# Two GNN layers: the first six node groups are gathered before the last two turns of edges are stored

### Which function is being tuned?

```python
# 6250 nodes x 128 features, 206250 edges sorted by dst
def _gcn_conv(x, src, dst, W, b):            # layer 1 and layer 2
    n = x.shape[0]
    h = x @ W.T
    loop = jnp.arange(n)
    src_a = jnp.concatenate([src, loop])
    dst_a = jnp.concatenate([dst, loop])
    deg = jax.ops.segment_sum(jnp.ones_like(dst_a, dtype=h.dtype), dst_a, num_segments=n)
    dinv = jnp.where(deg > 0, jax.lax.rsqrt(deg), 0.0)
    norm = dinv[src_a] * dinv[dst_a]
    out = jax.ops.segment_sum(h[src_a] * norm[:, None], dst_a, num_segments=n)
    return out + b

h = jax.nn.relu(_gcn_conv(x, src, dst, W1, b1))
x = _layernorm(x + _gcn_conv(h, src, dst, W2, b2), axis=-1)
# layer 3
pooled = jax.nn.relu((x[src] * edge_weight[:, None]) @ pool_w.T + pool_b)
aggregate = jnp.maximum(jax.ops.segment_max(pooled, dst, num_segments=n), 0.0)
out = jax.nn.relu(jnp.concatenate([x, aggregate], axis=-1) @ final_w.T + final_b)
x = _layernorm(x + out, axis=-1)
```

### Which lines change?

In the short way of layers 1 and 2 `gather_nodes` is replaced by `gather_early`, written out for the seven groups. Groups 0 to 5 wait for the stores of the first 29 turns (FT - LATE) and name only the rows of these turns as their source; the last group waits for all stores and names all rows. As the gather buffer is shared with the edge stage, group 0 also waits for half of the last turn's products of gathered rows and group 1 for all of them. The flag for the short way is now the product of two conditions, the second being that the last edge of the first 42 node tiles lies in the first 29 turns; TensorE transposes one more column for it, behind the two matmuls on the counts, and VectorE has one more small operation.

```diff
+LATE = 2
+                def gather_early():
+
+                    pool.wait_ge(stored[k][0], 32 * ((FT - LATE + 1) // 2))
+                    pool.wait_ge(stored[k][1], 32 * ((FT - LATE) // 2))
+                    for i in range(TURNS):
+                        h = i % 2
+                        if i < 2:
+                            pool.wait_ge(turned[k], (FT - 1) * UNITS + (2, UNITS)[i])
+                        till = (FT - LATE) * TC
+                        if i == TURNS - 1:
+                            till = FT * TC
+                            for b in range(2):
+                                pool.wait_ge(stored[k][b], 32 * ((FT + 1 - b) // 2))
+                        pool.wait_ge(node_win_ready, k * WINDOWS + i + 1)
+                        wait_alone(pool, agg_made, i + k * TURNS - 1)
+                        for j in range(TG):
+                            nc.gpsimd.indirect_dma_start(
+                                node_got[:, h, j, :], None, col_rows[k][0:till, :],
+                                bass.IndirectOffsetOnAxis(ap=node_win[:, h, j:j + 1], axis=0))\
+                              .then_inc(node_gathered[h], 16)
...
                     turn_pairs(pool, turn)
-                    for h in range(2):
-                        pool.wait_ge(stored[k][h], 32 * ((FT + 1 - h) // 2))
-                    gather_nodes(col_rows[k])
+                    gather_early()
...
-            pe.wait_ge(short_known, 1)
-            nc.tensor.matmul(bank_c[:, 1, P:P + 1], ones_row[:, :], short_f[:, :], start=True, stop=True)\
-              .then_inc(short_spread, 1)
-
             pe.wait_ge(count_done, 2)
             nc.tensor.matmul(bank_b[:, 0, 0:TILES], shift[:, :], count[:, 1:TILES + 1], start=True, stop=False)
             nc.tensor.matmul(bank_b[:, 0, 0:TILES], wrap[:, :], count[:, 0:TILES], start=False, stop=True)\
               .then_inc(shifted, 1)
+            at = (TURNS - 1) * TG
+            nc.tensor.transpose(bank_c[0:1, 1, 2 * P:3 * P], count[:, at:at + 1], ident[:, :]).then_inc(span_turned, 1)
+            pe.wait_ge(short_known, 1)
+            nc.tensor.matmul(bank_c[:, 1, P:P + 1], ones_row[:, :], short_f[:, :], start=True, stop=True)\
+              .then_inc(short_spread, 1)
...
-                dve.wait_ge(span_turned, 1)
+                dve.wait_ge(span_turned, 2)
                 step(nc.vector.tensor_reduce(spanr[:, :], bank_c[0:1, 1, 0:P], AX.X, ALU.max))
-                step(nc.vector.tensor_scalar(short_f[:, :], spanr[:, :], WIN - 0.5, None, ALU.is_lt))
+                step(nc.vector.tensor_scalar(early_f[:, :], bank_c[0:1, 1, 3 * P - 1:3 * P],
+                                             (FT - LATE) * TURN_CH * P + 0.5, None, ALU.is_lt))
+                step(nc.vector.scalar_tensor_tensor(out=short_f[:, :], in0=spanr[:, :], scalar=WIN - 0.5,
+                                                    in1=early_f[:, :], op0=ALU.is_lt, op1=ALU.mult))
                 nc.vector.tensor_copy(short_i[:, :], short_f[:, :]).then_inc(short_known, 1)
```

More of the change, by code:

```diff
@@ L174, in program @@
         short_f = sb("short_f", [1, 1])
+        early_f = sb("early_f", [1, 1])
         short_i = sb("short_i", [1, 1], I32)
@@ L469, in program @@
         flips += [("par", wraw, b, wt[:, b, :]) for b in range(5)]
-        SPAN_STEP, LOW_STEP, CELL_STEP, TILE_STEP, PREP = 4, 6, 9, 10, 14
+        SPAN_STEP, LOW_STEP, CELL_STEP, TILE_STEP, PREP = 4, 6, 9, 10, 15
         FLIPPED = len(flips)
```

### What does the profiler show before the change?

How to read it: one execution, slowest core, us unless ns; L and a number is a source line. 1 busy time by engine, 2 the same in 40 slices (tenths; PEclk the granted TensorE clock), 3 DMA queues, 4 the chain that set the end, 5 groups by cost and what they waited for, 6 DMA issues and landing times.

```text
span 3652.8 us, 79229 instructions
## 1 busy us (share of the span) xinstructions
PE 3125.6 (86%) x22125; PEld 2257.7 (62%) x22287; DVE 2233.2 (61%) x6414; ACT 1319.6 (36%) x3403; POOL 2528.7 (69%) x2661
## 2 busy tenths in 40 slices
PE   3399999997489999976899999998999999999983
PEld 1188888886488899965455555555555555555543
DVE  5688888885500000018677777777777777777767
ACT  5366666664200000004333333333333333333330
POOL 4566666664577777764777777777777777777765
PEclk9999999998699999988999999999999999999995
DMA  7355455555255555542455555555555555555552
GB/s 205 106 175 165 167 176 175 174 175 188 71 183 195 201 206 193 210 151 64 128 146 145 147 145 144 147 145 144 147 145 147 146 147 145 146 149 144 146 137 71
DMA packets 291048, 560.67 MB, mean 153 GB/s; under 512 B 65717, under 2 KB 178610, under 8 KB 282978
## 3 DMA queue, kind: packets, MB, share of 16 engines
q1 hardware_dynamic: 204082, 376.46, 31.2%
q0 software_dynamic: 86832, 182.82, 20.2%
HBM read 344.93 MB, written 214.10 MB: 153 GB/s over the span
## 4 chain that ended last, share of the span: by engine, by line
PE 63%; issue 10%; DMA 8%; DVE 7%; POOL 7%; ACT 3%; DVEq 1%; ACTq 0%; SPq 0%; POOLq 0%
PE bank_d L1143 23%; PE bank_a L1030 12%; PE bank_a L1005 9%; POOL got L720 6%; DMA got<-table,idx_win 6%; PE bank_d L1018 6%; PE bank_c L1052 4%; PE bank_b L1111 3%; PE bank_a L1119 2%; ACT got L880 2%; PE bank_c L1119 2%; DVE region L1485 1%; DMA region<-dst_rows,head_idx 1%; POOL got L710 1%; PE bank_b L1044 1%
## 5 line engine op out<-in xcount | busy, mean ns | idle before, releaser
L720 POOL DMA_INDIRECT got<-table,idx_win x1452 | 1376.6, 948 | 483.2 <-issue 367.1
L1143 PE MATMUL bank_d<-region 128*128 128x512 bf16 x5718 | 1337.9, 384 | 8.8 <-issue 0.4
L720 POOL DMA_INDIRECT got<-table,idx_turn x992 | 945.3, 953 | 459.4 <-issue 311.1
L1143 PEld LDWEIGHTS bank_d<-region 128*128 128x128 bf16 x5880 | 582.7, 99 | 632.3 <-issue 26.0
L1542 DVE TENSOR_SCALAR region<-bank_d 128x512 bf16<-128x512 bf16 x1960 | 705.2, 415 | 53.6 <-PE bank_d L1143 35.2
L880 ACT ACTIVATE got<-got,wgt_t 128x128 f32<-128x128 f32 x1452 | 463.8, 390 | 313.8 <-DMA got<-table,idx_win 312.5
L874 ACT COPY rows<-bank_b 128x512 f32<-128x512 f32 x403 | 236.2, 586 | 823.6 <-PE bank_b L1111 816.2
L1553 DVE TENSOR_TENSOR_SCAN scan<-mask,scan,bank_a 128x512 f32<-128x512 bf16 x241 | 308.4, 1279 | 191.2 <-PE bank_a L1119 191.0
L1485 DVE TENSOR_SCALAR region<-bank_d,cell_t 128x294 bf16<-128x294 bf16 x1116 | 404.5, 362 | 0.0
L1052 PE MATMUL bank_c<-region 128*128 128x294 bf16 x1116 | 326.7, 293 | 55.3 <-DVE region L1485 52.0
L1444 DVE TENSOR_TENSOR_SCAN scan<-region,scan,bank_d 128x96 f32<-128x96 bf16 x60 | 24.8, 414 | 551.2 <-PE bank_d L1018 549.1
(11 more groups left out here) (186 smaller groups left out, 3185.2 us busy)
## 6 DMA issues: line engine op xcount, KB each, us to landing
scan_rows<-rows SPq DMA_DIRECT2D x403, 256.0 KB
mask<-max_mask SPq DMA_DIRECT2D x363, 128.0 KB
kept_counts<-region SPq DMA_DIRECT2D x16, 2646.0 KB
region<-kept_counts SPq DMA_DIRECT2D x16, 2646.0 KB
kept_counts<-xin SPq DMA_DIRECT2D x15, 2646.0 KB
xin<-kept_counts SPq DMA_DIRECT2D x15, 2646.0 KB
got<-table,idx_win POOLq DMA_INDIRECT x1452
got<-table,idx_turn POOLq DMA_INDIRECT x992
```

The costliest lines, as they stand in the source:

```text
L720: nc.gpsimd.indirect_dma_start(got[:, s, c, :], None, table[k][:, :], bass.IndirectOffsetOnAxis(ap=window[:, c:c + 1], axis=0))\
L1143: a = nc.tensor.matmul(pick_bank, parts[:, n, t, :], hot_src[:, t % HOTS, :], start=(t == 0 and n == 0), stop=(t == TILES - 1 and n == 2))
```

### How long did it take before?

| what | value |
|---|---|
| median of 3 runs | 3655.92 us |
| the profiled execution | 3654.62 us |
| its span | 3652.8 us |
| its mean granted clock | 0.946 |
| PE busy | 3125.6 us (86%) |
| DVE busy | 2233.2 us (61%) |
| ACT busy | 1319.6 us (36%) |
| POOL busy | 2528.7 us (69%) |

### Did it help?

The kernel now needs 0.53% less time.

| | median | range | runs |
|---|---|---|---|
| before | 3658.24 us | 3654.46 to 3663.14 | 6 |
| after | 3639.24 us | 3637.47 to 3640.16 | 6 |

The ratio is 0.9947, with a 95% interval of 0.9934 to 0.9959: 19.0 us less. The two profiled executions are closer together: the one before took 3654.62 us and lies at the fast end of its runs, the one after took 3640.16 us and is the slowest of its own. (With the kernel before, the table has six runs; the prediction had three of them and their median, 3655.92 us.)

The account below looks back on a forecast made before the run. It took the kernel there as bound by a chain, last scan, turning back, all stores, then first gather, not a busy engine. 17 + 8 - 0.5 = about 24.5 us off 3655.92 gave 3631 us, range 3623 to 3641.

Parts of the forecast that it names:

- the two terms for the gathers: Node stages of layers 1 and 2: gathers starting once turn 28 is stored save 17 us and about 8 us.
- The term that failed: the flag: At the start of the kernel: the extra step of the flag costs under 0.5 us.
- Layer 1, 17 us forecast: Layer 1 node stage: first aggregation 22 us earlier, group 2 landing at 909 instead of 925.85, so 17 us stay.
- The terms that were too small: Layer 1, group 2: gathers run from 893 to 902 after the last scan ends at 891.0, and land at 909.
- Layer 2, 8 us forecast: Layer 2 node stage: gathers start at 1611, group 1 meets x's load, landing near 1633.5 instead of 1641.04, about 8 us.
- the pace as unchanged: Rest of both node stages: runs at its own pace and is only shifted.
- The rival: Counts and x loads keep their ends; layer 1 group 2, layer 2 group 1 only 6, 3 us earlier; 3647 us; no separate chance.

### Why was the prediction right, and where it missed?

- **Direction and range.** It forecast 24.5 us less, 3631 us within 3623 to 3641; the kernel took 3639.24 us, 19.0 us less and near the upper end of the range. The main cause is the one it named: VectorE no longer waits for the stores of the last turns and a gather behind them. In layer 1 that wait before the first aggregation was 21.93 us and is gone; the node stage went from 101.41 to 86.98 us. In layer 2 it went from 116.57 to 111.13 us. With the early gathers and the old flag the kernel took 3634.55 us beside 3657.73 before, 23.2 us less, near the 25 us of the two terms for the gathers, 17 for layer 1 and 8 for layer 2.
- **The term that failed: the flag.** The prediction gave it under 0.5 us, as an extra step at the start, and there it does cost little. It costs 5 us elsewhere: the edge stage of layer 1 took 761.75 us before and 766.77 us after, and 767.30 us with the flag alone and the gathers as before. What matters is that VectorE has one instruction more ahead of its loop. With the old flag and one idle VectorE comparison the stage took 767.13 us and the kernel 3641.17 us; without it 760.98 and 3634.55 us; with an idle TensorE transpose in its place 761.71 and 3634.68 us. In the slow loop one dense scan in each pass of two turns waits 0.72 us for its product, in the fast one 0.37 us, and 13 passes make 4.6 us. When layer 1 starts makes no difference: the loop is the fast one after a first gather at 128.59 and at 131.11 us. And the loop of layer 2 has no such wait: its last dense scan waits 0.44 us with the extra instruction and without. What inside VectorE makes the difference stays open. The Trainium skill, "Runtime: NRT & Kernel Launch", section "Instruction fetch mechanics", says that code comes in blocks of 256 instructions and that a taken branch out of the two blocks held forces a fetch; no run here shows whether a boundary of this kind lies behind the 0.35 us.
- **Layer 1, 17 us forecast, 14.4 in the trace.** The first aggregation came at once, as said, and group 2, whose gathers have to wait for the first aggregation, was held by the load of the kept counts, as said: used 9.3 us after the issue of its last gather. It came 15.3 us earlier behind the last scan than before, where 17 were forecast. The terms that were too small are two: group 2's gathers start 2.7 us behind the end of the last scan (896.66 to 899.39), as the aggregation and the copy of the indices stand between, and not 2; and its rows are used 8.3 us after the last gather instruction ended and not 7. Then the first table store, queued behind the counts (907.92), held the back step of the second group until 920.75, by 1.6 us. With the loads of the counts issued after the fifth table store group 2 was used 3.7 us after its last gather and the node stage took 82.38 us, another 4.6 us less: that is what this transfer still costs. The Trainium skill, "DMA: Bandwidth & Descriptors", section "Queues, rings and completion order", says that a DMA engine takes turns between the queues that have work for it, packet by packet. The trace agrees as far as it goes: the row gathers were slowed from 3.7 to 9.3 us and not stopped, while the store that stood behind the counts in the same queue took 12.8 us.
- **Layer 2, 8 us forecast, 5.4 in the trace.** The gathers started as early as said (1602.28, 4.3 us before the last scan), and group 1 was held by the load of x: used at 1625.27, 18.7 us after the scan, where it had been 25.4 us and 17.9 were forecast. That is 6.7 us, and at the third aggregation 7.9 us, near the 8. The rest was lost later in the stage, where the prediction took the pace as unchanged. In the fifth of the stage's seven steps, one for each group of node tiles, two groups of TensorE's matmuls for the next table ran at the lower of the two clock levels, and took 3.35 and 3.19 us in place of 1.82 and 1.73 us: of the 7.2 us by which the products of that step came earlier, 5.7 were left at the next. In the two kernels with the early gathers and without VectorE's extra instruction the stage took 106.97 and 107.02 us, 9.6 us less than before, in the three with it 111.1 us. Little of these 4 us reached the whole time, as the edge stage of layer 2 ahead of it was 3.5 us longer with the early gathers alone: both stages together took 734.1 us there and 734.8 us with the full change, against 740.5 us before. So in these profiles what the extra instruction costs the kernel is the 5 to 6 us of layer 1. With the full change but without the load of x the node stage took 102.66 us, and group 1 was used 12.8 us after the scan.
- **The rival.** It said that the loads would stand before the gathers until about where they ended before, that group 2 of layer 1 and group 1 of layer 2 would come only 6 and 3 us earlier, and that 3647 us would come out. They came 15.3 and 6.7 us earlier. The loads delay the gathers by 5.6 us in layer 1 and 5.9 us in layer 2, but the gathers that go out before the loads, groups 0 and 1 in layer 1 and group 0 in layer 2, escape them; therefore most of the gain stays.
- **Sum of the profiles:** 0.6 + 5.0 - 14.4 - 0.3 - 5.4 + 0.1 = -14.4 us. The medians say -19.0, since the profiled execution before was 3.6 us faster than its median and the one after 0.9 us slower.

The clock rows of the two kinds of kernel, at 1620 to 1700 us: first the early gathers alone, then the full change (PE, PEld, DVE, ACT and POOL busy us, granted clock, DMA share, GB/s).

```profile
1620.00:1700.00 80.00, 48.27 (x340) 43.96 (x341) 71.48 (x269) 38.95 (x49) 36.18 (x32) 0.86 0.27 75
```

```profile
1620.00:1700.00 80.00, 54.06 (x340) 49.40 (x339) 66.27 (x250) 36.07 (x45) 38.45 (x35) 0.77 0.27 75
```

About the same number of matmuls (x340) takes 54.06 us at a granted clock of 0.77 and 48.27 us at 0.86. The products of the fifth step, before and after the change:

```profile
1700.90 1.82 PE L1194 MATMUL bank_c<-wt,agg_t 128*128 128x128 f32 x14 [1.07 <-ACT agg_t L941]
1702.56 1.73 PE L1197 MATMUL bank_d<-wt,agg_t 128*128 128x128 f32 x14
```

```profile
1684.64 3.35 PE L1217 MATMUL bank_c<-wt,agg_t 128*128 128x128 f32 x14 [1.07 <-ACT agg_t L962]
1687.79 3.19 PE L1220 MATMUL bank_d<-wt,agg_t 128*128 128x128 f32 x14
```

The granted clock over them is 1.00 before the change (the level of 2.4 GHz) and 0.50 after it (1.2 GHz). Among the kernels with the early gathers and the load of x the stretch from 1620 to 1700 us shows 0.77, 0.77 and 0.78 with the extra VectorE instruction and 0.86 twice without it; without the load of x it is 0.84 with the instruction. Why the two should go together stays open, and that one causes the other is not shown.

### What carries over to other kernels?

Where a stage starts by gathering what the stage before stores last, ask which rows it really needs: a wait for the last of many stores can often be taken from all groups but one. Look next at the bulk loads issued at the same seam, as they take over as the longest wait. And when one instruction is added ahead of a tight loop, compare the loop's period in both traces, even if the instruction itself costs next to nothing.

### What did the runs show of the hardware?

- One VectorE instruction more ahead of a loop of some 47 us made the engine start 0.35 us later behind one wait in it, in each of its 13 passes. From the third to the 28th dense scan of layer 1, which spans the passes, the five profiles with it (flag or idle comparison) show 589.9 to 591.4 us and the three without it 585.0 to 585.5 us; the whole edge stage took 766.8 to 767.4 and 761.0 to 761.8 us. One more TensorE instruction did not do it, and the last dense scan of layer 2 waited 0.44 us with the VectorE instruction and without.
- A group of seven row gathers was used 3.7 us after the issue of its last one, and 9.3 us after it beside a load of 5.3 MB that was issued as the first of them went out.
- The node stage of layer 2 differed by 4.1 us with the same code in it (107.0 and 111.1 us), and groups of 14 of its matmuls took 1.8 us in some steps and 3.2 to 3.4 us in others. The edge stage ahead of it varied by 3.6 us too, so a stage is best judged together with its neighbour.
